# Six basis tiles instead of twelve among the edge slots, and another order of emptying, turning and value products in attention

### Which function is being tuned?

```python
# layer 0 (8 heads, D = 64)
scores = einsum('ehd,ehd->eh', q[row], k[col]) / 8 + bias
p = exp(scores - segment_max(scores, row)[row])
alpha = p / segment_sum(p, row)[row]
out = segment_sum(alpha[:, :, None] * v[col], row).reshape(512, 512) @ Wo + bo
# layer 1, twice (2 relations, 30 bases)
w = einsum('rb,bio->rio', att, basis)          # basis: 30 x 512 x 512
msg = where(edge_type == 0, gate0 * x[col] @ w[0], gate1 * x[col] @ w[1])
out = segment_sum(msg, row) + x @ root + bias
```

### What was edited?

Six tiles in place of twelve stand among the slots, one after every eighth batch; the other six are multiplied with those before the slots. In attention the turning comes four steps after the scores in place of three; ScalarE empties the turned rows at the head of its step, ahead of the exponentials; and TensorE turns the rows of a step before it multiplies by the values, and not after.

```diff
-TILES_BESIDE_SLOTS, BATCHES_A_TILE = 12, 4
+TILES_BESIDE_SLOTS, BATCHES_A_TILE = 6, 8
...
-LAG = 3
+LAG = 4
...
# ScalarE
             for i in range(STEPS + LAG + 1):
+                j = i - LAG
+                if 0 <= j < STEPS:
+                    probs_turned(j)
                 if i < STEPS:
                     exponentials(i)
...
                 if 2 <= i < STEPS + 2:
                     scaled(i - 2)
-                j = i - LAG
                 if j >= NC and j % NC == 0:
                     heads_out(j // NC - 1)
-                if 0 <= j < STEPS:
-                    probs_turned(j)
...
# TensorE
+                if 0 <= j < STEPS:
+                    turn_probs(j)
                 if j >= NC and j % NC == 0:
                     values(j // NC - 1)
-                if 0 <= j < STEPS:
-                    turn_probs(j)
                 if STEPS <= i < STEPS + PAIRS - 1:
                     heads_product(i - STEPS)
```

### What does the profiler show before the change?

How to read it: one execution, slowest core, us unless ns; L and a number is a source line. 1 busy time by engine, 2 the same in 40 slices (tenths; PEclk the granted TensorE clock), 3 DMA queues, 4 the chain that set the end, 5 groups by cost and what they waited for, 6 DMA issues and landing times.

```text
span 621.9 us, 6718 instructions
## 1 busy us (share of the span) xinstructions
PE 527.2 (85%) x2038; PEld 253.0 (41%) x2038; DVE 306.0 (49%) x766; ACT 210.2 (34%) x465; POOL 253.2 (41%) x208
## 2 busy tenths in 40 slices
PE   3467898887541999999998887969999999999996
PEld 1103232222200565666654333438744444444442
DVE  8992854003700788888888669073035001330033
ACT  1214111100003887878718677253201110001200
POOL 9677777777665898989930000000000000000000
PEclk9677989999665999999999999979999999999999
DMA  8995999999795233230040305882000000000001
GB/s 299 410 414 213 389 368 392 414 402 410 266 388 192 83 122 103 102 114 24 1 153 0 136 2 117 219 187 87 0 1 0 0 0 2 0 0 1 0 17 51
DMA packets 25586, 94.50 MB, mean 152 GB/s; under 512 B 4176, under 2 KB 6608, under 8 KB 18768
## 3 DMA queue, kind: packets, MB, share of 16 engines
q1 hardware_dynamic: 20592, 86.97, 38.5%
q10 hardware_dynamic: 864, 5.34, 2.2%
q0 software_dynamic: 4096, 1.78, 1.1%
HBM read 84.41 MB, written 9.67 MB: 151 GB/s over the span
## 4 chain that ended last, share of the span: by engine, by line
PE 60%; POOL 22%; issue 9%; ACT 4%; DVE 4%; DMA 1%; DVEq 0%; POOLq 0%; ACTq 0%
PE ps L948 28%; POOL edge_rows L446 20%; PE ps L1062 17%; PE ps L1153 5%; PE ps L1110 2%; PE ps L970 2%; PE ps L1073 2%; PE ps L1098 2%; DVE neg_max L844 1%; ACT pool_mem L586 1%; PE ps L943 1%; PE ps L1077 1%; ACT pool_mem L592 1%; DMA pool_mem<-edge_rows 1%; DVE stats L775 1%
## 5 line engine op out<-in xcount | busy, mean ns | idle before, releaser
L446 POOL DMA_INDIRECT edge_rows<-pool_mem x128 | 124.4, 972 | 48.1 <-issue 48.1
L830 DVE TENSOR_TENSOR dense<-ps,dense 128x160 f32 x384 | 103.3, 320 | 48.2 <-PE ps L1062 46.3
L1062 PE MATMUL ps<-qk,pool_mem 128*128 128x320 f32 x384 | 108.7, 441 | 19.7 <-ACT pool_mem L557 19.7
L300 POOL TENSOR_TENSOR qk<-pool_mem 128x1280 f32<-128x1280 f32 x48 | 110.8, 2338 | 14.3 <-PE ps L1062 9.1
L970 PE MATMUL ps<-ring,wrows 128*32 128x512 f32 x576 | 89.9, 680 | 21.1 <-DMA ring<-whole 18.5
L1062 PEld LDWEIGHTS ps<-qk,pool_mem 128*128 128x128 f32 x384 | 73.0, 193 | 60.4 <-issue 25.8
L948 PE MATMUL ps<-dense,qk 128*128 128x512 f32 x192 | 83.1, 592 | 0.0
L548 ACT ACTIVATE none<-iota_f,pool_mem 128x128 f32<-128x128 f32 x192 | 61.2, 390 | 3.8 <-DMA pool_mem<-edge_rows 2.3
L948 PEld LDWEIGHTS ps<-dense,qk 128*128 128x128 f32 x192 | 36.2, 190 | 44.0 <-issue 44.0
L948 PE MATMUL ps<-dense 128*128 128x512 f32 x96 | 47.2, 637 | 4.6 <-ACT dense L483 4.6
L970 PEld LDWEIGHTS ps<-ring,wrows 128*32 128x32 f32 x576 | 18.1, 116 | 75.6 <-issue 39.8
(11 more groups left out here) (148 smaller groups left out, 519.8 us busy)
## 6 DMA issues: line engine op xcount, KB each, us to landing
ring<-whole SPq DMA_DIRECT2D x48, 1024.0 KB, 8.7
ring<-left SPq DMA_DIRECT2D x16, 768.0 KB, 8.2
w_rows<-wrows SPq DMA_DIRECT2D x16, 256.0 KB, 7.5
dense<-w_rows SPq DMA_DIRECT2D x16, 256.0 KB
edge_rows<-dense ACTq DMA_DIRECT2D x2, 1296.0 KB, 14.6
pool_mem<-edge_rows ACTq DMA_DIRECT2D x1, 2160.0 KB, 9.0
edge_rows<-pool_mem POOLq DMA_INDIRECT x128
dense<-w SPq DMA_DIRECT2D x4, 512.0 KB, 5.3
```

Source lines behind the costliest of these rows:

```text
L300: eng.tensor_tensor(batch_of(rhs, b, RHS_TURNS).rearrange("p s (a r) -> p s a r", r=BIN), edges[:, own, 1:1 + NM].unsqueeze(3).to_broadcas ...
L446: pool.indirect_dma_start(out=edge_rows, out_offset=bass.IndirectOffsetOnAxis(ap=edge_idx[:, j:j + 1], axis=0), in_=fields[:, j, :], in_of ...
L830: dve.tensor_tensor(to, got[:, own], to, ALU.add).then_inc(added, 1)
L1062: mm(ps[:, slot_bank(s), 0:SLOT_W], targets[:, s % (TURNS * BATCH), :], rhs[:, s % (RHS_TURNS * BATCH), :], start=True, stop=True).then_in ...
```

### What were the times without the change?

| | before |
|---|---|
| median of 3 runs | 624.63 us |
| the profiled execution's own time | 623.68 us |
| its span in the profile | 621.9 us |
| TensorE multiplies busy | 527.2 us (85%) |
| VectorE busy | 306.0 us (49%) |
| ScalarE busy | 210.2 us (34%) |
| GpSimd busy | 253.2 us (41%) |
| chain that ended last: TensorE / GpSimd | 60% / 22% |
| mean granted clock of TensorE | 0.938 |

### Did it help?

New time over old: 0.9922, so faster.

The changed kernel took 619.64 us (median of 4 runs, 618.06 to 620.49) against 624.38 us for the kernel before beside it: a ratio of 0.9922, 95% interval 0.9900 to 0.9944. The forecast was 614.5 us. Of the 9.9 us that it took off, 4.7 us came.

What follows compares the result with a forecast made beforehand. TensorE was taken to keep setting the pace among the slots. From 624.6 us: minus 6.4 (slots), plus 0.8 (loads), minus 4.5 net in attention (6.0 gained, about 1.5 lost) gave 614.5 us, range 610.5 to 618.5 us.

Steps and rivals of the forecast that it cites:

- Tiles out of the slots: Among the slots: five whole basis tiles and one left-over tile leave the stretch, 6.85 us, of which 6.4 us was counted saved.
- TensorE should still set the pace: Among the slots: TensorE stays the pace, only just, as the 6.85 us removed is less than GpSimd's 9.1 us of waiting.
- Basis loads beside the last scatter and the edges: Before the slots: basis loads now run while the last scatter lands and the edges are fetched; 0.8 us allowed as cost.
- TensorE's waits in attention: In attention: waits before turns and value products mostly go with emptying first; 2.0 us per four steps, three times, 6.0 us.
- VectorE's wait stays in the main: In attention: VectorE's 4.76 us wait mostly remains, as the 3.65 us value product still stands between two scores.
- The lag of four costs 1.5 us at the end: At attention's end: one more turn behind the last scores and an exposed last emptying take back about 1.5 us.
- The strongest way to no gain: Loads delay scatters and edges several microseconds, GpSimd paces slots, 16 attention steps lengthen 0.5 us each: about 627 us.

### Why was the prediction wrong?

The time fell by 4.7 us where 9.9 us were forecast. **The main cause: the slots' half of the change, six basis tiles in place of twelve among the slots, was forecast at 5.6 us and is worth nothing.** With that half alone the kernel took 625.95 us beside 624.49 us. Its loads delay the start of the slots, and in the slots VectorE becomes the pace. The whole gain is attention's: with that half alone it took 616.00 us.

- **Tiles out of the slots, 6.85 us, counted as 6.4 us: the step that failed is "TensorE should still set the pace".** It was checked against GpSimd alone, which had 9.1 us of waits to spare. VectorE was not looked at. Its two adds a slot, its loads of offsets and one more gap make 19.26 us for 32 slots. TensorE needs 19.62 us for them with two whole tiles and 18.46 us with one. So with twelve tiles TensorE was the slower one; with six VectorE is, and only 3.75 us came. With VectorE's adds cut to four fields of five the stage was 6.97 us shorter than before the change, though its first slots and tile took 6.34 us at a granted clock of 0.50 in place of 5.29 us, and 8.44 us shorter with the basis loads cut as well. So the tiles were worth at least what was counted for them, and VectorE withheld the rest. GpSimd did not: its work was the same in these kernels, and the stage got shorter.
- **Basis loads beside the last scatter and the edges, 0.8 us: right mechanism, size missed by 3.0 us.** The first slot product came 3.78 us later. The last scatter took 5.46 us to land in place of 2.15 us, and the edges 5.58 us in place of 3.82 us. With the last eight tiles' loads cut to 8 of 128 partitions the scatter took 2.96 us, the edges 3.88 us, and 4.20 of the 5.07 us that had been added between the last scatter's issue and the first slot product were gone. The Trainium skill, "DMA: Bandwidth & Descriptors", section "Issuing engines are not separate DMA queues", says that DMAs started by the scalar, sync and GpSimd engines run on the same 16 DMA engines and interleave. The trace agrees: the basis loads, issued by SyncE, delayed GpSimd's scatter and the edges' fetch, which ScalarE issues, with the DMA share at 1.02 from 180 to 195 us (0.46 before).
- **TensorE's waits in attention, 6.0 us: too small.** Attention's first score began at nearly the same time in both profiles (324.10 and 324.13 us), the last one 7.63 us earlier (372.45 in place of 380.08 us), though 1.63 us of lowered clock lie between; so up to there the gain was 9.3 us. Four steps with a value product went from 17.0 to 13.47 us, 3.5 us and not 2.0 us. "VectorE's wait stays in the main" is where it failed: that wait, 4.76 us before, is 1.81 and 2.13 us in the kernel with attention's change alone, since the scores no longer fall behind.
- **The lag of four costs 1.5 us at the end: near in size, but the wrong sign for the lag as a whole.** From the last score step to the last head product it cost 3.97 us (25.60 to 29.57 us), 1.70 us of it by the lowered clock, so 2.3 us by itself. But without it there is no gain: the new orders with a lag of three took 624.37 us, each turn waiting 0.90 us for rows scaled only in the step before. The lag alone, in the old orders, took 635.48 us, 12.3 us slower, some 2.6 us of it by a lowered clock at the third value product. In the first case ScalarE scales a step's rows too late for the turn, in the second its exponentials wait for the turn and hold up the emptying; the lag with both new orders has neither wait. Which of the two orders (ScalarE's emptying, TensorE's turn ahead of the values) counts for how much was not tried apart.
- **The clock was in no term.** At the head of attention and at the third value product the granted clock was 0.57 and 0.72 in the changed kernel and 1.00 before, which cost 1.63 and 1.70 us. This is why attention gained 3.69 us there and 7.01 us alone. The first came behind an idle time of TensorE of 2.39 us at the end of the slots (1.55 us before), for VectorE was behind with its adds. That the idle time lowers the clock isn't shown: one kernel with 2.37 us there kept 1.00.
- **The strongest way to no gain that the prediction named** was a late start, GpSimd as the pace among the slots, and exponentials behind the emptying that lengthen each step of attention by 0.5 us. It was half right: the late start came, but it was VectorE and not GpSimd that became the pace, and the steps of attention got shorter (2.81 us ahead of the first value product, 2.47 us behind it).

In the spans of the two profiled runs: +3.78 - 3.75 - 3.69 + 0.46 = -3.20 us. The profiled run of the changed kernel was the slowest of its four, so the medians show more, 4.7 us.

### What carries over to other kernels?

When work is taken off the engine that sets the pace, compute the period of every other engine in that stage from its timeline, register loads included, and not only of the one that is seen to wait. When a load is moved ahead in time, look at what small transfer with somebody waiting on it is in flight there. When engines hand rows around in steps, write down the ring of waits that each lag and order makes: here a lag alone cost 12.3 us, the new orders alone gave nothing, and both together gave 8.5 us.

### What did the runs show of the hardware?

- A scatter of 128 rows that landed in 2.15 us with the DMA engines nearly free (share 0.05 from 190 to 193 us) took 5.46 us in the changed kernel and 6.02 us with the six tiles alone, beside basis loads that kept the DMA engines full (shares 1.02 and 1.01 from 180 to 195 us).
- An idle time of TensorE of 2.37 to 2.49 us was followed by a lowered clock in some runs and not in others. Ahead of the first score it was 2.39 us in the changed kernel (clock 0.57 from 324 to 328 us), 2.38 us with the six tiles alone (0.63 from 326 to 330 us) and 2.37 us with the basis loads cut (1.00 from 320 to 324 us). In four kernels with 1.53 to 1.55 us the clock there was 1.00. Ahead of the turn before the third value product it was 2.47 to 2.49 us in five kernels: by the chain, that value product then took 5.28 us in the changed kernel and with VectorE's adds cut, 4.15 us with adds and loads cut, and 3.58 us with attention's change alone and with the loads cut. What tips it was not found. Behind 3.20 us, with the lag alone changed, it took 6.25 us.
- A VectorE add of 128 x 160 in float32, PSUM with SBUF, is printed with 320 ns, but 16 in a row take 4.28 us, 268 ns each. After most rows of 16 adds, eight slots, there is a gap of 0.45 us; the profile lists 24 loads of offsets on VectorE's sequencer, one for every eight slots.
